# Order of first loads, the rank table of the instruction order, and the inverse root of the layer norms in a four-layer transformer kernel

**Profile.** The page is one execution under the profiler, slowest core; times in us unless marked ns, Lnnn a source line. Parts: engine busy times, 40 slices in busy tenths (PEclk is TensorE's granted clock), DMA queues, the critical chain, the costliest instruction groups (busy, mean ns, idle before and its releaser), DMA issues. The chain is left out here.

```text
span 3181.9 us, 44338 instructions
## 1 busy us (share of the span) xinstructions
PE 2728.9 (86%) x13325; PEld 1239.0 (39%) x13376; DVE 1961.1 (62%) x4404; ACT 1523.8 (48%) x2745; POOL 672.6 (21%) x970
## 2 busy tenths in 40 slices
PE   5799998899789997899978866786789899989968
PEld 3433343334423244244354544543324323323625
DVE  7697666460658825755643688577985477775231
ACT  2045546663437755465744433333153475747332
POOL 4010001211221103111123345433231010121020
PEclk9699999999859999799997977787699999979959
DMA  5412122311442124411355425321311132242140
GB/s 180 122 55 87 43 61 71 114 29 64 131 120 74 48 53 155 141 32 48 94 161 161 110 97 159 98 82 49 91 58 33 30 95 55 79 133 58 34 133 31
DMA packets 254274, 275.88 MB, mean 87 GB/s; under 512 B 60485, under 2 KB 195424, under 8 KB 253664
## 3 DMA queue, kind: packets, MB, share of 16 engines
q1 hardware_dynamic: 242783, 271.58, 28.9%
q0 software_dynamic: 11264, 1.46, 0.3%
HBM read 157.36 MB, written 114.09 MB: 85 GB/s over the span
## 5 line engine op out<-in xcount | busy, mean ns | idle before, releaser
L1403 ACT ACTIVATE probs<-ring_b 128x512 f32<-128x512 f32 (+1 forms) x1728 | 906.6, 603 | 547.7 <-PE ring_b L1269 441.7
L1565 DVE TENSOR_REDUCE row_max<-ring_a 128x1 f32<-128x1024 f32 x512 | 602.8, 1219 | 172.8 <-PE ring_a L1225 170.2
L1269 PE MATMUL ring_b<-q_ring,k_ring 100*128 100x512 bf16 x1536 | 516.8, 386 | 43.6 <-ACT probs L1403 21.7
L1225 PE MATMUL ring_a<-k_ring,q_ring 96*128 96x512 bf16 x1536 | 494.0, 417 | 39.2 <-DVE row_max L1565 13.7
L1299 PE MATMUL ring_c<-probs,v_and_ones 128*17 128x512 f32 x3072 | 406.4, 606 | 4.8 <-ACT probs L1403 4.6
L1683 POOL CAST neg_max_parts<-neg_max 16x128 bf16<-16x128 f32 x112 | 34.2, 306 | 1520.1 <-ACT neg_max L1397 1194.5
L1562 DVE CUSTOM_DVE_ANT_0 w_mlp<-ring_a,w_mlp 128x1024 bf16<-128x1024 f32 x256 | 301.0, 1221 | 78.2 <-PE ring_a L1225 77.1
L1225 PEld LDWEIGHTS ring_a<-k_ring,q_ring 96*128 96x128 bf16 x1536 | 130.0, 101 | 399.6 <-issue 325.9
L1609 DVE TENSOR_TENSOR x_tok<-x_tok,ring_a 128x512 f32<-128x512 f32 x96 | 66.0, 687 | 345.7 <-PE ring_a L1334 224.4
L1269 PEld LDWEIGHTS ring_b<-q_ring,k_ring 100*128 100x128 bf16 x1536 | 144.2, 98 | 344.9 <-issue 233.0
L1322 PE MATMUL ring_b<-h_feat,w_mlp 128*128 128x512 f32 x512 | 235.1, 608 | 2.4 <-ACT h_feat L1368 1.8
(11 more groups left out here) (138 smaller groups left out, 3338.2 us busy)
## 6 DMA issues: line engine op xcount, KB each, us to landing
q_ring<-scr_q SPq DMA_DIRECT2D x128, 384.0 KB, 4.1
scr_q<-split SPq DMA_DIRECT2D x64, 384.0 KB, 2.6
k_ring<-scr_k SPq DMA_DIRECT2D x64, 384.0 KB, 5.0
scr_q<-split SPq DMA_DIRECT2D x64, 256.0 KB, 3.1
scr_out<-out_stage SPq DMA_DIRECT2D x128, 128.0 KB, 2.4
scr_out<-out_stage SPq DMA_DIRECT2D x64, 256.0 KB, 2.5
h_feat<-scr_out SPq DMA_DIRECT2D x56, 256.0 KB
reciprocals<-scr_recip SPq DMA_DIRECT2D x56, 256.0 KB
```

The costliest lines, as they stand in the source:

```text
L1225: last = mm(ps[:, half * BLOCK:(half + 1) * BLOCK], q[0:PARTS, h, t * P:(t + 1) * P], k_view(g)[0:PARTS, h, half * BLOCK:(half + 1) * BLOC ...
L1269: last = mm(ps[:, :], k_view(g)[0:ROWS, h, s.kt * P:(s.kt + 1) * P], q[0:ROWS, h, q0:q0 + BLOCK], start=not g.masked, stop=True)
L1403: f(PT[0:n, s.pt, :], ps[0:n, :], ACT.Exp, **kw).then_inc(b_evac, 1)
L1565: v.tensor_reduce(NM[:, s.nm, s.u:s.u + 1], ps, AX.X, ALU.max).then_inc(a_evac, 1)
```

**Timings so far.**

| what | value |
|---|---|
| median of 3 runs | 3182.39 us (3174.97 to 3182.47) |
| profiled execution, its own time | 3183.74 us |
| its span | 3181.9 us |
| mean granted TensorE clock | 0.897 |
| TensorE busy | 2728.9 us (86%) |
| VectorE busy | 1961.1 us (62%) |
| ScalarE busy | 1523.8 us (48%) |
| GpSimd busy | 672.6 us (21%) |
| TensorE (L1269) waiting for probs of ScalarE | 21.7 us in 50 waits |
| TensorE (L1150) waiting for x_norm of VectorE | 94.8 us in 20 waits, 12.6 of them before the first block |
| L1440, one small VectorE operation of the root | 204 ns |

**Computes.**

```python
def ln(x, eps):                     # affine part from the condition or from weights
    m, v = x.mean(-1), x.var(-1)
    return (x - m) * rsqrt(v + eps)

# L0: full self-attention with rope and mask, cross-attention with mask, tanh gelu (eps 1e-5)
x = x + g1 * (attn(rope(q), rope(k), v, mask) @ W_o)
x = x + g2 * (attn(ln(x) @ W_q, ctx @ W_k, ctx @ W_v, kv_mask) @ W_co)
x = x + g3 * (gelu(mod(ln(x)) @ W1 + b1) @ W2 + b2)
# L1: full self-attention, ln of the context, tanh gelu (eps 1e-6)
# L2: self-attention in shifted windows of 128; cross-attention over the 16 largest
#     scores of 77 (top-k); MLP silu(a) * b (eps 1e-6)
# L3: full self-attention and cross-attention with rope, erf gelu (eps 1e-5)
```

**Modification.**

- The seven first loads become four (`cond`, `ident`, `modb`, `cols`) that all engines wait for, with only the first block of `x` among them. The second block, the rope tables and the rotation matrix come behind, the context with the masks; they have a semaphore of their own. `mods` has the first rank, and its second load waits for the first values.
- The masks are converted in 16 tiles by ScalarE and not in 2 operations by GpSimd; consumers wait for their own tile. GpSimd fills its constants as 32-bit words. The cast of the identity and the scaling of two bias columns go from VectorE to ScalarE.
- The root of a layer norm has no Ln and Exp any more. VectorE takes an integer seed (a shift and a subtraction) and makes three Newton steps.
- The planner gets other latencies (`lat`), start times, ranks, reaches and yields, so the order of all steps changes. An MLP begins only once its gate thread has the W2 buffer.

```diff
@@ -85,7 +85,7 @@
...
-        self.free = {e: 0.0 for e in ("PE", "ACT", "DVE", "POOL", "SP")}
+        self.free = dict(PE=8.5, ACT=7.0, DVE=4.0, POOL=0.5, SP=3.0)
...
-            if s["kind"] in ("root", "ctx_root"):
-                self.table = "exp"
-            elif eng == "ACT" and "fn" in s and s["fn"] != self.table:
+            if eng == "ACT" and "fn" in s and s["fn"] != self.table:
...
-RANK = {k: tuple(r) for k, r in dict(init=[1, 1, 1, 1], mod=[4, 4, 4, 4], prep=[2, 2, 2, 6], out=[0, 0, 0, 3], ctx=[3, 5, 8, 4], load=[9, 3, 6, 7], cross_f=[1, 2, 0, 2], cross_s=[7, 7, 7, 7], mlp=[2, 7, 9, 2], self_f=[2, 7, 7, 6], self_pv=[7, 8, 8, 8], self_s=[6, 1, 6, 2], tk=[0, 0, 0, 0], tk_s=[5, 5, 0, 5], win_f=[5, 5, 5, 5], win_s=[6, 6, 5, 6]).items()}
-REACH = dict(PE=0.15, ACT=0.1, DVE=1.2, POOL=0.35, SP=0.5)
-YIELD = dict(ACT=0, DVE=-0.5, POOL=-0.5, PE=0.5)
-DELAY = [8.0, 200.0]
-LATER = [2.5, 0.0, -0.5, 1.5]
+RANK = {k: tuple(r) for k, r in dict(init=[7, 4, 4, 4], mod=[6, 6, 6, 6], prep=[2, 6, 0, 4], out=[0, 0, 0, 0], ctx=[9, 9, 9, 9], load=[9, 0, 5, 1], cross_f=[5, 4, 4, 9], cross_s=[4, 7, 8, 2], mlp=[4, 4, 1, 2], self_f=[2, 7, 7, 8], self_pv=[8, 7, 9, 9], self_s=[2, 4, 2, 6], tk=[0, 0, 0, 0], tk_s=[3, 3, 1, 3], win_f=[3, 3, 6, 3], win_s=[7, 7, 6, 7]).items()}
+REACH = dict(PE=0.15, ACT=0.5, DVE=0.25, POOL=2, SP=0.5)
+YIELD = dict(ACT=-0.5, DVE=-0.5, POOL=-0.5, PE=0.2)
+DELAY = [7.5, 200.0]
+LATER = [4.5, 0.5, -0.5, -4.5]
...
     def init():
-        yield do("mask_load", [("SP", 3.0)], lat=9.0)
+        yield do("early_load", [("SP", 1.9)], lat=8.0)
+        yield do("mask_load", [("SP", 4.0)], lat=9.0)
         load = p.steps[-1]
+        for which in "qt":
+            for tile in range(TILES):
+                s = yield do("mask", [("ACT", 1.05)], after=[load], counts=["mask_n"], which=which, tile=tile)
+            p.raise_flag("mask_" + which, s)
+
+    def fills():
         for w in ("k_ones", "q_ones"):
-            s = yield do(w, [("POOL", 8.0)])
+            s = yield do(w, [("POOL", 4.0)])
         p.raise_flag("ones", s)
-        for w in ("q", "t"):
-            s = yield do("mask", [("POOL", 7.2)], after=[load], which=w)
-            p.raise_flag("mask_" + w, s)
+        yield ("flag", "mask_q")
+        load = [s for s in p.steps if s.kind == "mask_load"][0]
         s = yield do("mask_kv", [("POOL", 3.0)], after=[load])
...
         for n, (l, i) in enumerate(NORMS):
+            if n == 1:
+                yield ("flag", ("att", 0, 0, False, "v"))
...
-            p.spawn(gate_thread(l, b, i), rank("out"))
+            p.spawn(gate_thread(l, b, i), rank("out"), 12.0)
             p.spawn(values(st, key), rank("prep"))
-        p.spawn(layer_norm(l, b, i, blks, key), rank("prep"))
+        p.spawn(layer_norm(l, b, i, blks, key), rank("prep"), DELAY[b])
...
-            s = yield do("stats", [("DVE", 2.1)], after=[src], counts=["stats_n"], l=l, i=i, b=b, blk=blk, src=src)
-            root = yield do("root", [("ACT", 2.95)], after=[s], counts=["root_n"], l=l, b=b, blk=blk, of=s)
+            s = yield do("stats", [("DVE", 4.1)], after=[src], l=l, i=i, b=b, blk=blk, src=src)
             xn, last, _ = yield ("get", "XN")
-            n = yield do("norm", [("DVE", 2.2)], after=[root, last], counts=["xn_n"], l=l, i=i, b=b, blk=blk, xs=xn, last=last,
-                         root=root)
+            n = yield do("norm", [("DVE", 1.6)], after=[s, last], counts=["xn_n"], l=l, i=i, b=b, blk=blk, xs=xn, last=last)
...
             _, last, uses = yield ("get", "W2")
+            p.raise_flag(key + ("has",), None)
...
-        s = yield do("max_put", [("POOL", 1.5)], after=[d], lat=1.6, g=g, ms=ms, of=d)
+        s = yield do("max_put", [("POOL", 1.5)], after=[d], lat=2.8, g=g, ms=ms, of=d)
...
+        yield ("flag", ("gate", l, b, 2, "has"))
...
-    p.spawn(init(), (0, 0, 0, 0), 4.0)
-    p.spawn(mods(), (2, 0, 0, 0), 2.0)
+    p.spawn(init(), rank_of("init", 0, 0, 0), 4.3)
+    p.spawn(fills(), (0, 0, 0, 0))
+    p.spawn(mods(), (-1, 0, 0, 0))
...
-            for dst, src in ((COND[:, 0], ins["cond"]), (IDF[:], ins["ident"]), (MODB[:], ins["modb"]), (COLS[:], ins["cols"])):
-                sp.dma_start(dst, src).then_inc(consts_in, 16)
+            sp.dma_start(COND[:, 0], ins["cond"]).then_inc(consts_in, 16)
+            sp.dma_start(IDF[:], ins["ident"]).then_inc(consts_in, 16)
             x_load(0, 0)
-            x_load(0, 1)
-            for dst, src in ((ROTM[:], ins["rotm"]), (CTXT[:], ins["ctxt"]), (MISC[:, 0:1024], ins["rope0"])):
-                sp.dma_start(dst, src).then_inc(consts_in, 16)
+            sp.dma_start(MODB[:], ins["modb"]).then_inc(consts_in, 16)
+            sp.dma_start(COLS[:], ins["cols"]).then_inc(consts_in, 16)
 
             for s in steps:
-                if s.kind == "mask_load":
+                if s.kind == "early_load":
+                    x_load(0, 1)
+                    sp.dma_start(MISC[:, 0:1024], ins["rope0"]).then_inc(tables_in, 16)
+                    sp.dma_start(ROTM[:], ins["rotm"]).then_inc(tables_in, 16)
+                elif s.kind == "mask_load":
+                    raw = PT[:, :, :].rearrange("p s t -> p (s t)")
+                    sp.dma_start(raw[:, 2048:4096].bitcast(u8).rearrange("p (t q) -> p t q", t=TILES),
+                                 ins["mask_q"].rearrange("(t p) q -> p t q", p=P)).then_inc(mask_in, 16)
+                    sp.dma_start(raw[:, 0:2048].bitcast(u8).rearrange("p (t q) -> p t q", t=TILES),
+                                 ins["mask_t"].rearrange("(t p) q -> p t q", p=P)).then_inc(mask_in, 16)
+                    sp.dma_start(KVU[PARTS:PARTS + 1, 0:40].bitcast(u8)[:, 0:BATCH * CTX], ins["kv_row"]).then_inc(mask_in, 16)
+                    sp.dma_start(KVU[0:CTX, 40:41].bitcast(u8)[:, 0:BATCH], ins["kv_col"]).then_inc(mask_in, 16)
                     x_load(1, 0)
                     x_load(1, 1)
-                    raw = PT[:, :, :].rearrange("p s t -> p (s t)")
-                    sp.dma_start(raw[:, 0:2048].bitcast(u8).rearrange("p (t q) -> p t q", t=TILES),
-                                 ins["mask_t"].rearrange("(t p) q -> p t q", p=P)).then_inc(mask_in, 16)
-                    sp.dma_start(raw[:, 2048:4096].bitcast(u8).rearrange("p (t q) -> p t q", t=TILES),
-                                 ins["mask_q"].rearrange("(t p) q -> p t q", p=P)).then_inc(mask_in, 16)
-                    sp.dma_start(KVU[PARTS:PARTS + 1, 0:40].bitcast(u8)[:, 0:BATCH * CTX], ins["kv_row"]).then_inc(mask_in, 16)
-                    sp.dma_start(KVU[0:CTX, 40:41].bitcast(u8)[:, 0:BATCH], ins["kv_col"]).then_inc(mask_in, 16)
+                    sp.dma_start(CTXT[:], ins["ctxt"]).then_inc(tables_in, 16)
...
-            pe.wait_ge(consts_in, 16 * 7)
+            pe.wait_ge(consts_in, 16 * 4)
             for t in range(4):
                 last = mm(PC[:, t * P:(t + 1) * P], IDF[:], IDF[:], start=True, stop=True)
             last.then_inc(c_clear, 1)
             pe.wait_ge(cond_ready, 1)
-            pe.wait_ge(setup_dve, 1)
+            pe.wait_ge(setup_act, 3)
             for s in steps:
...
-                            pe.wait_ge(mask_ready, 2)
+                            pe.wait_ge(mask_ready, TILES + s.kt + 1)
...
             f = nc.scalar.activation
-            act.wait_ge(consts_in, 16 * 7)
+            raw = PT[:, :, :].rearrange("p s t -> p (s t)")
+            act.wait_ge(consts_in, 16 * 4)
             f(COND[:, 1], COND[:, 0], ACT.Silu).then_inc(cond_ready, 1)
+            f(IDB[:], IDF[:], ACT.Copy).then_inc(setup_act, 1)
+            f(COLS[:, :, 0:2], COLS[:, :, 0:2], ACT.Copy, scale=0.25).then_inc(setup_act, 1)
+            f(COLS[:, :, 4:6], COLS[:, :, 4:6], ACT.Copy, scale=0.25).then_inc(setup_act, 1)
+            act.wait_ge(setup_act, 3)
             act.wait_ge(setup_dve, 1)
             for s in steps:
-                if s.kind == "turn":
+                if s.kind == "mask":
+                    act.wait_ge(mask_in, 64)
+                    dst, src = (MASKQ, raw[:, 2048:4096]) if s.which == "q" else (MASKT, raw[:, 0:2048])
+                    f(dst[:, s.tile, :], src.bitcast(u8).rearrange("p (t q) -> p t q", t=TILES)[:, s.tile, :], ACT.Identity,
+                      scale=-NEG, bias=NEGC[:, 0:1]).then_inc(mask_ready, 1)
...
-                elif s.kind in ("root", "ctx_root"):
-                    act.wait_ge(stats_ready, s.of.stats_n + 1)
-                    if s.kind == "root":
-                        y, t, var = RSTD[:, s.b, s.blk, 0, :], RSTD[:, s.b, s.blk, 1, :], MV[:, s.b, s.blk, :, 1]
-                    else:
-                        y, t, var = CRSTD[:, 0, :], CRSTD[:, 1, :], CMV[:, :, 1]
-                    f(t, var, ACT.Ln).then_inc(act_step, 1)
-                    act.wait_ge(act_step, s.root_n + 1)
-                    f(y, t, ACT.Exp, scale=-0.5).then_inc(root_ready, 1)
...
-            def finish_root(y, t, var):
-                link(v.tensor_tensor(t, y, y, ALU.mult))
```

(103 more changed lines are left out.)

**Estimate beforehand.** The prediction took TensorE to bound the kernel, busy 2728.9 of 3181.9 us. Its terms summed as 3182 - 25 (start) - 27 (x_norm) - 10 (probs) + 15 (VectorE) - 20 (order) = 3115 us, range 3045 to 3180.

**After the run.** Faster: a run takes 3.0% less time than it did.

The changed kernel takes 3087.22 us (median; 3083.67 to 3097.3) against 3182.43 us: a ratio of 0.9698, 95% interval 0.9653 to 0.9744. Forecast were 3115 us. The profiled execution has a span of 3095.5 us.

A forecast was written before the change was run, and what follows sets the result against it.

The forecast's parts named there:

- the root's: Layer norm roots moved to VectorE: minus 27 us for x_norm waits, minus 10 for probs waits, plus 15 for VectorE work.
- a better order: Where the clock is 0.78 to 0.80 and the two batches overlap badly: minus 20 us, the least certain term.
- shorter waits for x_norm: TensorE's x_norm waits behind the start, 82 us: a third of them saved by the new root, minus 27 us.
- shorter ScalarE queues: TensorE's waits for probs, 21.7 us: about half taken back, minus 10 us.
- more VectorE work: Nine more small VectorE operations per root, most of the cost where VectorE is already busy: plus 15 us.
- The start: Before the first projection: fewer loads waited for, scaling and masks on ScalarE; projection near 23 us, minus 25 us.
- The strongest way to the other side: Both batches enter the top-k layer together, TensorE idles 50 to 80 us more: 3215 us; chance of slower 0.10.

**Why the time came out in the range, and which terms missed.**

The forecast was 3115 us with a range of 3045 to 3180, and faster; 3087 us were measured. The total was near for a sum whose terms were partly wrong, and that it was near is in good part luck: the size and the place of the order's gain and the size of the root's missed, and the parts depend on each other.

- **The main cause is the order of the last layer.** With the old ranks for the last layer alone, and its old shift of batch element 1, put back into the changed kernel, it took 3176.4 us, a ratio of 0.9965 to the kernel before against 0.9698: 85 of the 96 us are gone. From the end of the third layer to the end of the kernel every traced kernel with the old ranks of the last layer takes 660 to 666 us, and every one with the changed kernel's list of steps 550 to 561 us, whichever root and start it has. The new order lets batch element 1 catch up, so that the two elements end at 3031 and 3091 us and not at 3008 and 3178. With one element left, TensorE waits for links of its chain: in the last 182 us of the kernel before it idled 44.5 us at a granted clock of 0.76, with one wait of 14.2 us for the normalised attention output; in the last 95 us now 6.0 us at 1.00. The forecast had taken 20 us for a better order and put it where the clock was 0.78 to 0.80, in the top-k layer. This term failed in size and place: that layer is left as thinly filled as before, with 138 and not 133 of 200 us from 1800 on, at a clock of 0.74.
- **The parts do not add up one by one.** The new order with the old start and root took 3157.6 us, only 0.6% less than before: it gains 106 us in the last layer, but enters it 82 us later than the kernel before. Root and start take 53 of these 82 us back. The gain needs the order and the parts that it was made for. The sum's assumption that each term holds whatever the order failed.
- **The root was taken as minus 22 us** (27 for shorter waits for x_norm, 10 for shorter ScalarE queues, against 15 for more VectorE work). In the old order the new root alone made the kernel 1.1% slower, 3208.4 us. In the new order, putting the old root back made it slower by 50 to 59 us. Kernels with the root on VectorE and idle Ln and Exp with their table loads on ScalarE tell the halves apart. Freed ScalarE gives 24 us in the old order and 51 in the new one, where 10 were forecast. VectorE's added work, less the wait that it removes, costs 58 us in the old order and about nothing in the new one, where the forecast had 15 for the work less 27 for the shorter chain, a gain of 12. VectorE had waited 40.3 us for the root in the old order and waits 73.5 us in the new one with the old root, against some 75 us of added operations.
- **The chain was shorter, but it was the smaller thing.** The wait of TensorE for x_norm fell by 14 us, from 94.8 to 80.5, about half of the 27 forecast; and when, with the new root in the old order, the norms were moved up, it fell from 111.3 to 41.7 us with no gain at all: three other waits on VectorE's and ScalarE's results rose by 52 us together. A wait's total is no sum of time to be won.
- **The waits for probs were forecast to halve** from 21.7 us; they fell to 7.4. Neither part does this alone: they were 16.4 us with the new root in the old order, and 23.8 us in the new order with the old root and start. A root on ScalarE takes more than its 2.96 us. With idle roots in the new order ScalarE also stood 101 us before statistics that were not ready, the rest of its list behind it, against 78 us with idle roots in the old order. Whether this difference makes the 51 us against the 24 was not tested.
- **The start was right in size, its path is not shown.** The first projection was forecast near 23 us and started at 27.3 instead of 48.4; just before it TensorE waited 3.9 us for the gate's weights. The term was minus 25 us; with the old start in the new order the kernels were slower by 19 us (old root) and 28 us (new root). But in that order the old start sets the first projection back only to 34.1 us (new root), so 14 of the 21 us come with the order, which puts GpSimd's mask conversions behind the first norms. Nor does the trace show a lead that passes to the end: with the new root it is 6 to 12 us at the end of the first layer and gone by the end of the second, and the profiled spans are 3094.9 us with the old start and 3095.5 without. The first is the fastest of its four executions, the second the slowest of its four, and the difference stands in the timed medians, 3105.6 against 3087.2 us. With the old root the traces keep a lead of 23 to 29 us from the first layer to the end.
- **The strongest way to the other side** was a new order that leaves the top-k layer badly filled, at 3215 us. It did not come in the changed kernel. But something near it is what one constant of the planner does: with 0.221 and not 0.22 us the same ranks gave a list that took 3228.2 us, with 139.7 us of TensorE waits for top-k scores and not 46.4, and with element 0 alone for the last 158 us. That the list of the changed kernel was a good one is thus no property of the ranks.

Left open: how much of the order's worth comes from the ranks and how much from the corrected latencies; they were not run apart, nor were the last layer's ranks and its shift. Nor was an order made by new ranks for the old root, so the 50 to 59 us of the root, and the 51 us of the freed ScalarE, hold for a list that had no place for it.

The Trainium skill, page "ScalarE: Activation LUTs", section "What ACT_TABLE_LOAD costs", puts a load at about 1283 ns, which this trace agrees with, and a whole switch with its drain at about 2.66 us. The trace shows 1.51 us from one load to the next with a 0.20 us activation between (39.40 to 40.91 us); the measurement decides. The same page, section "Table sets: the hidden batching unit", has Ln and Exp share one set and one load; in this kernel each of the 49 pairs had two, 49 at the Ln and 49 at the Exp, so the change removed twice what that rule would leave to remove.

**What to carry to other kernels.**

Where a list of steps is made by a simulation, a part of the kernel and its list are one change: test a faster part with a list made for it, and expect that a cheap-looking nudge can move the time more than the part does (here 4.4% against 1.6 to 1.8%). Look at the end first, at how far apart the parallel strands finish: here the last one ran alone for 170 us, and TensorE was granted a clock of 0.76. Work moved off one engine is worth what stood behind it in that engine's list and what TensorE was waiting for there (24 and 51 us for 142 us of ScalarE work), and it costs what the receiving engine was about to hand on.

**What the runs showed of the hardware that was not expected.**

- The scaling of 8 columns, 6.95 us on VectorE beside a fill by GpSimd in the kernel before, takes 0.20 us on ScalarE, beside a fill too.
- Some small operations of VectorE ended only with GpSimd's operation beside them. In the kernel before, that scaling ended at 20.48 us and the fill at 20.45; a pair on 128x2 and one on 128x4, which take 0.23 and 0.17 us in the changed kernel, took 6.13 and 5.29 us and ended at 32.2 and 39.3 us, the two mask conversions at 32.19 and 39.29. The statistics between them took 1.39 us, as elsewhere.
- Fills by GpSimd over the same bytes take half the time as 32-bit words, 2.65 and not 5.21 us for k_ring, 3.51 and not 6.92 for q_ring.
- VectorE's small operations on 128x4 start 0.20 us apart, 0.16 to 0.17 of them busy, so that 14 in a chain cost 2.8 us.
- The same list of steps repeated within 0.5% in four executions, while the list from a planner constant that differs by 1 ns took 4.4% longer.
